# The tail of an attention and feed-forward kernel: one written order for each engine, half of the hidden roundings on ScalarE, no idle products of TensorE

### What is the reference?

```python
def act_quant(x):
    scale = 127.0 / jnp.clip(jnp.max(jnp.abs(x), axis=-1, keepdims=True), EPS, None)
    return (jnp.clip(jnp.round(x * scale), -128.0, 127.0), scale)

def qlinear(x, w, b):
    xq, sx = act_quant(x)
    wq, sw = weight_quant(w)                      # -1, 0 or 1
    return jnp.einsum('bsd,hd->bsh', xq, wq) / (sx * sw) + b

def _L1_ffn_ref(x, w1, b1, w2, b2, gamma, beta):  # 128 -> 512 -> 128
    h = layernorm(x, gamma, beta)
    h = qlinear(h, w1, b1)
    h = jax.nn.gelu(h, approximate=False)
    return qlinear(h, w2, b2)

x = x + jnp.tanh(g_xattn[1]) * _L1_xattn_ref(_layernorm(x, axis=-1), ctx_1024, ctx_1024, ...)
x = x + jnp.tanh(g_ffn[1]) * _L1_ffn_ref(_layernorm(x, axis=-1), ...)
```

### Which lines change?

- Up to the last exp the steps are as before. Behind it each engine has a written list of calls instead of steps.
- TensorE turns two pairs (turn_hidden 0 and 1, 2 and 3, 4 and 5, 6 and 7) and makes their down products behind that; the idle products in turn_hidden are gone.
- ScalarE makes GELU of pairs 0 and 1 directly behind the last exp, and rounds the odd tile of each pair (`round_out`); VectorE rounds the even one, as before.
- Largest value, its reciprocal and its product with the weights' mean have a column of their own for each tile (`top2`, `fine2`, `back2`), which takes away the waits for their reuse.

```diff
...
+        top2 = sb("top2", [P, NT])
+        fine2 = sb("fine2", [P, NT])
+        back2 = sb("back2", [P, NT])
...
+        g_odd_rounded = sem("g_odd_rounded")
...
             def hidden_back(j):
                 pool.wait_ge(g_bound, j + 1)
-                wait(pool, x_done, j - 1)
-                r = slice(2 * (j % 2), 2 * (j % 2) + 2)
-                nc.gpsimd.tensor_tensor(back_[:, 1, r, 0], top[:, 1, r, 0], wback[:, 1:2].to_broadcast([P, 2]),
+                r = slice(2 * j, 2 * j + 2)
+                nc.gpsimd.tensor_tensor(back2[:, r], top2[:, r], wback[:, 1:2].to_broadcast([P, 2]),
                                         ALU.mult).then_inc(g_back, 1)
...
-            for s in range(3, NT + 4 + NP):
+            for s in range(3, NT + 3):
...
-                if exists(s - NT - 4, NP):
-                    hidden_back(s - NT - 4)
-                    add_bias_2(s - NT - 4)
...
+            norm_back(12)
+            add_bias(15, 1)
+            add_bias_2(0)
+            inverse_root(13)
+            norm(13, 1)
+            add_bias_2(1)
+            norm_back(13)
+            add_bias_2(2)
...
                 wait(pe, gT_ready, j - 1)
-                busy(nc, p_s[:, 2 * (j % 2), 0:256], ident[:], v["wq_a"][:, 0:256], 2)
-                pe.wait_ge(g_rounded, 2 * j + 2)
+                pe.wait_ge(g_rounded, j + 1)
+                pe.wait_ge(g_odd_rounded, j + 1)
                 for i in range(2):
...
-            for s in range(1, NT + 4 + NP):
+            for s in range(1, NT + 1):
...
-                if exists(s - NT - 4, NP):
-                    down(s - NT - 4)
-                if exists(s - NT - 3, NP):
-                    turn_hidden(s - NT - 3)
...
+            mix(14, 0, 1)
+            up(11, 1)
+            probs_T(15, 1, 0)
+            probs_T(15, 1, 1)
+            turn_attention(14, 0)
+            out_proj(14, 0)
+            turn_norm(12, 0)
+            mix(15, 1, 0)
+            mix(15, 1, 1)
+            turn_hidden(0)
+            turn_hidden(1)
+            turn_attention(15, 1)
+            up(12, 0)
+            down(0)
+            out_proj(15, 1)
+            down(1)
+            turn_hidden(2)
+            turn_hidden(3)
+            down(2)
+            turn_norm(13, 1)
+            down(3)
+            up(13, 1)
+            turn_norm(14, 0)
+            turn_hidden(4)
+            turn_norm(15, 1)
+            up(14, 0)
+            turn_hidden(5)
+            up(15, 1)
+            down(4)
+            down(5)
+            turn_hidden(6)
+            turn_hidden(7)
+            down(6)
+            down(7)
...
+            def round_out(t):
+
+                act.wait_ge(g_fine, t // 2 + 1)
+                nc.scalar.activation(hid[:, t, :], hid[:, t, :], ACT.Copy, bias=MAGIC, scale=fine2[:, t:t + 1])\
+                    .then_inc(g_odd_rounded, 1)
+
...
-            for s in range(2, NT + 2 + NP):
+            for s in range(2, NT + 1):
...
-                if s == NT + 1:
-                    gelu(0)
-                if s >= NT + 2 and exists(s - NT, NP):
-                    gelu(s - NT)
...
-                if s == NT + 1:
-                    gelu(1)
-                if exists(s - NT - 2, NP):
-                    hidden_out(s - NT - 2)
+            exp(15, 1)
+            gelu(0)
+            gelu(1)
+            attention_out(14, 0)
+            probs_out(15, 0)
+            probs_out(15, 1)
+            norm_out(12, 0)
+            gelu(2)
+            round_out(1)
+            round_out(3)
+            gelu(3)
+            hidden_out(0)
+            hidden_out(1)
+            attention_out(15, 1)
+            gelu(4)
+            round_out(5)
+            gelu(5)
+            round_out(7)
+            hidden_out(2)
+            hidden_out(3)
+            round_out(9)
+            norm_out(13, 1)
+            norm_out(14, 0)
+            round_out(11)
+            gelu(6)
+            norm_out(15, 1)
+            hidden_out(4)
+            hidden_out(5)
+            gelu(7)
+            round_out(13)
+            round_out(15)
+            hidden_out(6)
+            hidden_out(7)
...
             def hidden_largest(j):
                 dve.wait_ge(gelu_done, j + 1)
-                wait(dve, g_back, j - 1)
-                nc.vector.tensor_reduce(top[:, 1, pair(j), 0], hid[:, 2 * j:2 * j + 2, :], AX.X, ALU.max,
+                nc.vector.tensor_reduce(top2[:, 2 * j:2 * j + 2], hid[:, 2 * j:2 * j + 2, :], AX.X, ALU.max,
                                         apply_absolute_value=True).then_inc(g_max, 1)
 
...
             def hidden_round(t):
                 dve.wait_ge(g_fine, t // 2 + 1)
-                nc.vector.tensor_scalar(hid[:, t, :], hid[:, t, :], fine[:, 1, t % 4], MAGIC,
+                nc.vector.tensor_scalar(hid[:, t, :], hid[:, t, :], fine2[:, t:t + 1], MAGIC,
                                         ALU.mult, ALU.add).then_inc(g_rounded, 1)
...
-            for s in range(NT + 4 + NP):
-                if exists(s - NT - 1, NP):
-                    hidden_largest(s - NT - 1)
+            for s in range(NT):
                 if exists(s - 3, NT):
                     row_stats(s - 3, (s - 3) % 2)
-                if exists(s - NT - 2, NP):
-                    hidden_round(2 * (s - NT - 2))
-                if exists(s - NT - 1, NP):
-                    hidden_bound(s - NT - 1)
...
+            row_stats(13, 1)
+            shift(15, 1)
+            row_moments(13, 1)
+            attend(14, 0)
+            norm_round(12, 0)
+            hidden(11)
+            norm_largest(13, 1)
+            norm_factors(13)
+            hidden_largest(0)
+            hidden_largest(1)
+            output(14, 0)
+            hidden_bound(0)
+            hidden_factor(0)
+            hidden_round(0)
+            hidden_bound(1)
+            hidden_factor(1)
+            hidden_round(2)
+            hidden_largest(2)
+            row_stats(14, 0)
+            row_moments(14, 0)
+            attend(15, 1)
+            hidden_bound(2)
+            hidden_largest(3)
+            hidden(12)
+            hidden_bound(3)
+            hidden_factor(2)
+            hidden_round(4)
+            output(15, 1)
+            row_stats(15, 1)
+            hidden_largest(4)
+            norm_largest(14, 0)
+            hidden_factor(3)
+            hidden_round(6)
+            final(0)
+            row_moments(15, 1)
+            norm_round(13, 1)
+            final(1)
+            norm_factors(14)
...
+            hidden_factor(5)
+            hidden(13)
+            final(2)
+            hidden_round(10)
+            hidden(14)
+            hidden_largest(6)
+            hidden(15)
+            final(3)
+            hidden_bound(6)
+            hidden_factor(6)
+            hidden_round(12)
+            hidden_largest(7)
+            hidden_bound(7)
+            hidden_factor(7)
+            hidden_round(14)
+            final(4)
+            final(5)
+            final(6)
+            final(7)
```

More of the change, by code:

```diff
@@ L1251, in attention_ffn @@
     C = FF // P
-    NP = NT // 2
+    NP, LAST = NT // 2, 16
+    assert NT == LAST
     BUSY = {1: 2, 2: 2, 3: 1}
@@ L1400, in _ @@
                     norm(s - 6, s % 2)
-                if exists(s - NT - 4, NP):
-                    hidden_back(s - NT - 4)
-                    add_bias_2(s - NT - 4)
                 if exists(s, NT):
                     normalise(s, s % 2)
+            norm_back(12)
[6 more added lines that the diff above has]
+            add_bias_2(2)
+            add_bias_2(3)
+            add_bias_2(4)
+            add_bias_2(5)
+            hidden_back(0)
+            add_bias_2(6)
+            hidden_back(1)
+            inverse_root(14)
+            norm(14, 0)
+            hidden_back(2)
+            hidden_back(3)
+            inverse_root(15)
+            norm(15, 1)
+            norm_back(14)
+            hidden_back(4)
+            add_bias_2(7)
+            norm_back(15)
+            hidden_back(5)
+            hidden_back(6)
+            hidden_back(7)
         @block.tensor
@@ L1813, in hidden @@
                                                ALU.mult, ALU.add).then_inc(hid_ready, 1)
-            def pair(j):
-                return slice(2 * (j % 2), 2 * (j % 2) + 2)
             def hidden_largest(j):
                 dve.wait_ge(gelu_done, j + 1)
-                wait(dve, g_back, j - 1)
-                nc.vector.tensor_reduce(top[:, 1, pair(j), 0], hid[:, 2 * j:2 * j + 2, :], AX.X, ALU.max,
+                nc.vector.tensor_reduce(top2[:, 2 * j:2 * j + 2], hid[:, 2 * j:2 * j + 2, :], AX.X, ALU.max,
                                         apply_absolute_value=True).then_inc(g_max, 1)
@@ L1825, in hidden_bound @@
                 dve.wait_ge(g_max, j + 1)
-                nc.vector.tensor_scalar(top[:, 1, pair(j), 0], top[:, 1, pair(j), 0], EPS, 1.0 / 127.0, ALU.max, ALU.mult)\
-                    .then_inc(g_bound, 1)
```

(31 more changed lines are left out.)

### What did one profiled run look like?

One profiled execution on the slowest core, in us unless ns is written; L12 is line 12 of the kernel. 1 busy time (PEld: TensorE's weight loads), 2 busy tenths in 40 slices (PEclk: granted clock), 3 DMA queues, 4 the chain that ended last, 5 costly groups with the idle time before them and its releaser, 6 DMA issues. The chain is left out here.

```text
span 428.9 us, 10603 instructions
## 1 busy us (share of the span) xinstructions
PE 383.9 (90%) x3641; PEld 282.8 (66%) x3654; DVE 332.2 (77%) x933; ACT 255.9 (60%) x506; POOL 226.7 (53%) x372
## 2 busy tenths in 40 slices
PE   8799989999999999999999999988888887765765
PEld 7356656666666666786578887856666766654554
DVE  3789998999989998885738874665588888866772
ACT  2478757777777777766542224445777676773252
POOL 4575497566666666632300002773788887656021
PEclk9999999999999999999999999999999999975799
DMA  5889999100000000000000000000000000000011
GB/s 160 245 146 136 135 125 127 14 3 2 2 2 2 2 2 2 0 2 2 2 2 0 0 2 2 0 2 2 2 2 3 2 2 2 2 2 0 16 38 49
DMA packets 61284, 13.29 MB, mean 31 GB/s; under 512 B 51488, under 2 KB 60592, under 8 KB 61232
## 3 DMA queue, kind: packets, MB, share of 16 engines
q1 hardware_dynamic: 59776, 11.94, 18.8%
q10 hardware_dynamic: 1328, 0.66, 0.5%
q0 software_dynamic: 128, 0.00, 0.0%
HBM read 11.55 MB, written 1.05 MB: 29 GB/s over the span
## 5 line engine op out<-in xcount | busy, mean ns | idle before, releaser
L397 POOL TENSOR_TENSOR a_rn<-a_ssq,neghalf 128x8 f32<-128x8 f32 x48 | 79.0, 1655 | 30.1 <-DVE a_ssq L996 25.6
L996 DVE TENSOR_REDUCE a_ssq<-q_home 128x8 f32<-128x512 f32 x48 | 32.3, 673 | 6.4 <-ACT q_home L783 6.3
L486 PE MATMUL a_x<-wkv_a,a_kvT 128*128 128x512 f32 x64 | 34.5, 621 | 0.9 <-ACT kv_home L789 0.8
L91 POOL TENSOR_TENSOR moments<-moments,eps_row 128x1 f32<-128x1 f32 x32 | 6.2, 195 | 54.9 <-DVE moments L86 54.6
L789 ACT ACTIVATE kv_home<-a_x,maskcol 128x512 f32<-128x512 f32 x32 | 21.9, 684 | 18.4 <-PE a_x L486 18.4
L1750 DVE TENSOR_REDUCE b_mx<-b_s 128x16 f32<-128x1024 f32 x16 | 19.6, 1225 | 10.4 <-PE b_s L1461 10.3
L1338 POOL TENSOR_TENSOR b_k<-b_ksb,quad 128x256 f32<-128x256 f32 x32 | 19.0, 614 | 14.3 <-ACT b_ksb L1625 14.3
L1015 DVE TENSOR_REDUCE a_mx<-a_s 128x4 f32<-128x512 f32 x32 | 22.0, 686 | 2.0 <-PE a_s L512 1.9
L413 POOL TENSOR_TENSOR a_yr<-a_ymv,eps_row 128x1 f32<-128x1 f32 x16 | 3.1, 192 | 38.0 <-DVE a_ymv L1039 38.0
L801 ACT ACTIVATE kv_home<-a_m,cols 128x512 f32<-128x512 f32 x32 | 22.0, 686 | 0.8 <-PE a_m L500 0.7
L531 PE MATMUL a_m<-kv_home,p_home 128*64 128x65 f32 x512 | 22.0, 228 | 0.3 <-ACT p_home L811 0.3
(11 more groups left out here) (293 smaller groups left out, 1186.7 us busy)
## 6 DMA issues: line engine op xcount, KB each, us to landing
w_gu<-in_L_ffn_Wg_dram SPq DMA_DIRECT2D x4, 512.0 KB, 9.1
w_gu<-in_L_ffn_Wu_dram SPq DMA_DIRECT2D x4, 512.0 KB, 11.1
w_d<-in_L_ffn_Wd_dram SPq DMA_DIRECT2D x8, 256.0 KB, 7.8
out_dram<-xs SPq DMA_DIRECT2D x8, 128.0 KB, 1.8
xs<-in_x_dram SPq DMA_DIRECT2D x1, 640.0 KB, 11.4
cs<-in_ctx_dram SPq DMA_DIRECT2D x1, 640.0 KB, 10.9
wkv_a<-in_L_xattn_Wkv_dram SPq DMA_DIRECT2D x1, 512.0 KB, 8.4
nat<-in_L_ffn_w_dram SPq DMA_DIRECT2D x2, 256.0 KB, 3.1
```

The lines of the kernel that those rows point to most:

```text
L397: nc.gpsimd.tensor_tensor(rn[:, tp, i, :], ssq[:, tp, i, :], neghalf[:, 0:H0], ALU.pow)\
L486: nc.tensor.matmul(p_x[:], kvT[:, tp, b * 2 * S:(b + 1) * 2 * S], wkv_a[:, INNER:2 * INNER], start=True, stop=True).then_inc(vproj_done, 1)
L996: nc.vector.tensor_reduce(ssq[:, tp, i, :], sq[:, i, :].rearrange("p (h d) -> p h d", h=H0), AX.X, ALU.add).then_inc(reduced, 1)
```

### How fast was the old version?

| | |
|---|---|
| time, median of 3 runs | 430.23 us (429.57 to 431.01) |
| the profiled execution | 430.68 us, span 428.9 us |
| TensorE, mean granted clock | 0.976 |
| start of the last exp on ScalarE | 379.84 us |
| load of the GELU table | 380.92 us, 1.28 us |
| last final sum on VectorE | 426.05 us, 0.61 us |

### What did the forecast say?

It took the tail behind the last exp as bound by a circle of copy, down product, idle products and transposes, no engine full: 430.2 us less 7.4 (idle products) less about 5.3 (overlap, earlier start) gives 417.5, range 412.5 to 423.5.

### What happened to the run time?

Run time went down by 3.2%.

The changed kernel takes 416.44 us (median of 4 runs, 415.57 to 416.76) against 429.90 of the kernel before on the same chip (429.12 to 431.01): a ratio of 0.9682, 95% interval 0.9655 to 0.9709. The profiled execution took 416.76 us with a span of 414.8 us. The last exp starts at 379.60 us, where it started at 379.84 before, so the difference lies behind it: from there to the end the span has 35.2 us instead of 49.1.

What follows compares the result with a forecast made beforehand.

Steps and rivals of the forecast that it cites:

- its 1.3 us on top: Whole kernel: timed runs lie 1.3 us above the profiled span, added to the predicted span of 416.5 us.
- The bound by busy time: From 381 us on: VectorE has some 28 us of work, ScalarE some 26, so neither ends before about 409 us.
- Eight roundings to ScalarE: Tail: 8 roundings of 0.48 us move from VectorE to ScalarE, estimated there at 0.6 us each.
- The clock: Tail: TensorE's clock, 0.50 from 382 us, returns for part of the tail through dense real products; span 416.5 us.
- the split of the sum: Tail: 430.2 us less 7.4 of idle products and about 5.3 from overlap and the earlier start.
- 7.4 us (8 x 0.92) on the idle products: Tail chain of TensorE and ScalarE: taking idle products out saves 0.92 us in each of eight pairs, 7.4 us.
- overlap and the earlier start: Tail: copies and transposes overlap and the first pairs' GELU starts sooner, saving about 5.3 us.
- following the new orders call by call: Tail: tracing the written calls ends the span near 420.5 us at half clock, near 412 at full clock.

Runs made afterwards that it cites:

- run with pairs one by one: Changed kernel with TensorE's list alone altered: each pair's down product ahead of the next pair's transposes; ratio 0.9801 to the kernel before, tail 41.9 us.

### Why was the prediction right, and where its sum was not?

The prediction said 417.5 us (412.5 to 423.5) and gave a gain of 12.7 us; the kernel took 416.44 us, with a ratio that is worth 13.7 us of 430.2. Its own span of 416.5 us and its 1.3 us on top make 417.8, a slip of 0.3.

**The main cause.** In the kernel before, every pair of tiles walked alone through a circle of TensorE and ScalarE behind 404 us: ScalarE's copy out of the transposed pair 1.03, down product 0.62, idle products 0.92, transposes 0.89 us. The written orders break this circle: TensorE turns the next pair while ScalarE copies the one before, and all engines get work of ready pairs while the last tiles' attention is still under way: between 381 and 404 us VectorE was busy 20.7 us instead of 14.5 and ScalarE 18.8 instead of 10.5. With the idle products taken out and the roundings shared with ScalarE, but the old steps, the kernel took 0.9914 of the time of before; with the written orders as well it took 0.9682. So the orders are worth some 10 of the 13.7 us. Two runs show how much of it is the overlap of a pair's copy with the next pair's transposes. Putting a pair's transposes ahead of the down product of the pair before it, a swap of two calls and nothing else in the old steps, took the kernel to 0.9837 (7 us). Putting each down product back ahead of the next pair's transposes in the written orders cost 5 us (0.9801) and lengthened the profiled stretch behind the last exp by 6.7 us. The clock is part of these figures. In the kernel before, the idle products, transposes and down product that stand in the chain between 390 and 402 us took 8.3 us at the half clock, where the same five pieces take 4.2 at the full one, so about 4 us hung on the clock there; this is an estimate from the chain, and no run gave the written orders without the sooner return of the clock.

**The bound by busy time: right.** The prediction took some 28 us of VectorE and 26 of ScalarE from 381 us on and said that neither could end before about 409. From 381 us on VectorE is busy 27.5 and ScalarE 24.3 of 33.8 us in the kernel after, VectorE's line of largest values is first in the chain of waits, and its last call but the closing two final sums ends at 409.8 us.

**Eight roundings to ScalarE: right in direction, one price off.** The change rounds the odd tile of each pair on ScalarE. A rounding takes 0.72 us there, where 0.6 was estimated from a copy of twice the width, and 0.48 on VectorE. ScalarE had the room. With all roundings on VectorE and the rest as changed, the profiled stretch behind the last exp grew by 3.7 us, 38.9 instead of 35.2, and the ratio was 0.9782. VectorE's busy time grew by 2.7 us of that, and most of the rest goes with a fall of the clock from 404 to 407.5 us. So of the change's gain this part carries about 3 us on top of the written orders, up to 4 with the clock. In the old steps it brought hardly anything: 0.9933 with only the idle products taken out, 0.9914 with ScalarE's roundings too, and there VectorE did not lead the chain of waits. The Trainium skill, "ScalarE: Activation LUTs", section "What ACT_TABLE_LOAD costs", gives 186 ns plus 0.833 ns an element for an ACTIVATE with immediate scale and bias, and about 93 ns more for a [128,1] pointer operand; for 512 elements and one such operand that is an estimate of 706 ns by the page, and the trace agrees with its 0.71 to 0.72 us. What the prediction's estimate seems to have left out is the scale read for each partition: in the kernel before, a plain copy of 512 columns took 0.59 us, and an ACTIVATE of 512 with such a scale 0.68.

**The clock: the event right, its cause not separated.** The prediction expected that a dense stretch of real products would bring the clock back sooner. It was at 0.50 from 382 us on in both kernels. Before, it stayed there until 402 us. In the kernel after, TensorE turned two pairs back to back from 387.5 to 391.1 us, and from 392 us on it was granted 1.00. The Trainium skill, "TensorE: Matmul & The Clock Gate", section "What's actually happening", says that the throttled state is the default and that activity releases it, between 1.2 and 2.4 GHz; both levels and that order of events are in this trace. But with each down product put back ahead of the next pair's transposes the clock was back at 392.4 us too, 13.7 us behind the last exp's start against 12.0, and was lost again at 396; so the back-to-back transposes are not shown to be what brought it back. What it would have brought to have the full clock from 382 us on was not tried.

**The step that failed: the split of the sum.** It put 7.4 us (8 x 0.92) on the idle products and 5.3 on overlap and the earlier start. Taken out of the old steps alone, the idle products gave 2.9 us (0.9933), not 7.4. Their price had been read from the chain at the full clock and was right there: a pair took 2.62 us without them, 3.53 with them. (In the whole chain of the kernel before they stand six times at 0.92 us and twice at 1.8 to 1.9 of the half clock, 9.2 us in all, so 7.4 was not too much for what was in the chain.) What failed is the step from this price to the time, which took the clock to be the same without them. The profiled execution without them ran at 0.50 from 403 to 413 us, and a pair took 3.86 us there. With ScalarE's roundings as well, the profiled execution kept 1.00 from 406 us on and a pair took 2.88 us; the clock had come back only at 405 us. So whether idle products hold the clock stays open; that a pair takes 3.86 us at the half clock and 2.62 at the full one is shown. Put back into the written orders, they lengthened the profiled stretch behind the last exp by 1.0 us, and the ratio was 0.9691 beside 0.9682. The overlap and earlier start, given 5.3 us without a working, were worth some 10. That the sum came within 1.1 us of the measured time is luck: its two errors cancelled. The forecast rested less on this split than on following the new orders call by call, which gave a span of 412 at the full clock and 420.5 at the half one, around the measured 414.8.

**What stays open.** The parts are not additive: their worth depends on which engine limits and on the clock, and the ratios carry 0.3 to 0.8% of uncertainty each, so the shares above are good to 2 or 3 us. How the written orders' gain beyond the overlap divides among the earlier GELU calls, the place of the last tiles' norm and the separate columns was not tried. In the run with the two calls swapped, VectorE waited 0.44 us a pair for GpSimd before it could reuse the column of largest values; the changed kernel, with a column for each tile, has no such wait.

### What carries over to other kernels?

When a chain of waits goes round through the same few calls, look first for an order in which one buffer of the circle is drained while the next is filled: two swapped calls gave half of what a full rewrite of the tail gave. A cost read off such a chain (idle products of 0.92 us a round) is not what its removal brings, because other work may end almost as late (put back here, 4.6 us of the chain lengthened the tail by 1.0) and because TensorE's clock may change with it. For a tail with many ready pieces, the sum by engine gives the floor, and following the written calls one by one at both clock levels gives a usable range.

### What did the runs show of the hardware that was not expected?

- The same program varied by some 6 us from one execution to the next, with idle products and without. The kernel before took 428.65 to 435.0 us in 19 executions at a mean granted clock between 0.984 and 0.963; in the old steps without idle products the seven executions compared took 424.4 to 430.7 us at 0.976 to 0.955. Roughly, the lower the clock, the longer the time.
- What a waiting TensorE does to the clock could not be told from its busy share. From 398 to 403 us the kernel after was busy on TensorE 2.47 of 5 us with 19 products and kept 1.00. The run with pairs one by one was busy 2.80 of 5 us with 18 products from 393 to 398 us, and within these its clock fell to 0.50, at 396.
- Two falls came about 1 us behind a wait of TensorE for ScalarE of some 2 us: in the old steps without idle products it waited 2.12 us until 400.74 and the clock fell at 401.6; with the two calls swapped it waited 2.09 us until 399.04 and the clock fell at 400.2. Between 392 and 405 us the kernel after never waited more than 0.95 us and kept 1.00. In the run with pairs one by one the longest wait ahead of the fall was only 1.37 us, so no rule is read from this.
